# Rounding of a feed-forward's weights moved from its start into the attention before it, in a four-layer language-model tower on one core

## The chip, the cores and the metric

The kernel runs on one core of one Trainium2 chip, as one program launched once. The metric is the device time of that core in microseconds; lower is better. Layers are counted from 1 in the text (layer 3 has the prefix L2 in the code and l2 or f2 in tile names; the trace prints the feed-forward's tiles with f_).

## What is computed

The reference takes 4 x 512 token numbers, looks up rows of 256 numbers and runs four layers, each an attention and a feed-forward behind a layer norm, with a residual sum. Layer 3, cut to what matters here:

```
h = h + attention(layernorm(h))     # 8 heads of 64, causal, relative bias, then Wo + bo
x = layernorm(h)
gate = fp4(x) @ fp4(w_gate).T       # w_gate, w_up: 704 x 256
y    = fp4(x) @ fp4(w_up).T
h = h + fp4(silu(gate) * y) @ fp4(w_down).T     # w_down: 256 x 704
# fp4(x): per block of 16 numbers scale = max(max|x| / 6, 1e-12);
# x / scale goes to the nearest of 0, .5, 1, 1.5, 2, 3, 4, 6 with its sign; times scale
```

So the three weight matrices are rounded too, and that depends on nothing but the weights.

## The kernel before, in words

The activations `h` stay in on-chip memory as 16 tiles of 128 rows x 256 (4 batches of 4 tiles). Every stage is a block in which each engine has its own instruction list, written by hand in its order; engines meet only through semaphores, and a block ends when all engines have ended theirs. DMAs of the stages in question are issued from SP's queue.

**Attention of layer 3** (`attend_rows`, used by layer 1 too with other options). A stage before it has left keys `k_all`, queries `q_all` (16 planes of 512 columns each, four per batch) and values `v_all` (16 tiles of 8 heads x 64). Work goes by pairs of heads p = 0 .. 15, four per batch (`PB`), in `TURNS` turns t of `NS` = 3 steps j, software-pipelined: in turn t TensorE scores pair t (two groups of scores per step, L1399), transposes the probabilities of pair t - 1 (L1422) and multiplies those of pair t - 2 with the values (`weigh`, L1443, at j = 1); from turn 6 on it also projects one finished tile of output per turn at j = 0 (L1457). Scores and projected output share four slots of PSUM and go round in them; a slot is free again when VectorE has taken it. The transposes share two slots, copied out in turns by ScalarE (L1495) and VectorE (L1541). VectorE's list per step: add the bias to two groups of scores and take their maximum (L1527), one copy (L1541); at j = 0 also the inverse of the sums (L1548), the addition of an output tile to `h` (L1561) and the statistics of the tile before (L110); at j = 2 the product that finishes pair t - 2 (`finish`, L1553). ScalarE takes the exponentials (L1485) behind VectorE's additions; the first transpose of a turn waits for all exponentials of the pair before. GpSimd adds the output bias to `h` at the start and spreads the inverses once a turn (L1388). SP only loads Wo and the bias. The keys of batch 0 are read last in turn 3, the values of batch b in turn 4b + 5.

**Feed-forward of layer 3** (`ffn2`). SP waits for two memsets of GpSimd that clear the last, half filled tiles of gate and up, and fetches the three matrices into `rg`, `ru`, `rd` (128 x 1536, 1536 and 1408) in five DMAs. VectorE finishes the moments of the layer norm, waits for all five DMAs, and rounds matrix by matrix in place with `cut_fp4` (L2528): nine passes, each waiting for the one before it:

```
c(dve.tensor_reduce(top, v, AX.X, ALU.max, apply_absolute_value=True))
...
c(dve.tensor_tensor(x, x, magic, ALU.add))
c(dve.tensor_tensor(x, x, magic, ALU.subtract))
return dve.tensor_tensor(v, v, bcast(top, 2, shape), ALU.mult)
```

TensorE then turns the weights in 14 groups (8 for gate and up, of 4 and 2 blocks by turns; 6 for down, of 2 blocks) into two slots of PSUM, each group waiting for its matrix (`w_cut`) and its slot, and ScalarE copies each group out (L2695). ScalarE's list begins with the root for the layer norm, the normalised tiles 0 and 1 (L2681), then the 14 copies, then the lift (half of the rounding, L2687) of tile 0. Behind that 16 tiles go through a pipeline in which VectorE rounds activations, TensorE makes the two products of each tile with the gate and up weights (L2760) and the product with the down weights (L2769).

`program` frees keys, queries and values of attention before `ffn2` begins, and clears all semaphores in between.

Of the kernel before, what the change touches and what calls it, by code (L numbers as in the profile page):

```python
# [14 lines left out]
F32 = mybir.dt.float32  # L15
BF16 = mybir.dt.bfloat16
I32 = mybir.dt.int32
# [6 lines left out]
P = 128  # L24
# [1256 lines left out]
                        turn_x(b + 1)  # L1281


def attend_rows(nc, tag, h, ident, stats, v_all, q_all, k_all, table, w, a):

# [40 lines left out]
    with ExitStack() as stack:  # L1326
# [19 lines left out]
        weighed, inverted, finished = s.sem("weighed"), s.sem("inverted"), s.sem("finished")  # L1346
        widened = s.sem("widened")

        loads = [(wo[:], w["wo"])]
        if has_bo:  # L1350
            loads.append((bo[:], w["bo"]))
# [11 lines left out]
        with nc.Block() as block:  # L1363

            @block.sync
            def _(sp):
                for to, src in loads:
                    sp.dma_start(to, src).then_inc(ready, 16)

            @block.gpsimd  # L1370
            def _(pool):
# [142 lines left out]
            @block.vector  # L1514
            def _(dve):
                def add(p, k):
                    n, u = score_no[p, k], k % 2
                    if p == 0 and k == 0 and window:
                        dve.wait_ge(masked, 3)
                    if k == 0 and p >= 2:  # L1520
                        dve.wait_ge(turned, (N + 1) * (p - 2) + N)
                        dve.wait_ge(exped, 8 * (p - 1))
                    dve.wait_ge(scored, 2 * NS * p + k + 1)
                    at = 0
                    for qb in STEPS[k // 2]:
# [36 lines left out]

                def statistics(i):
                    dve.wait_ge(taken, output_no[i] + 1)
                    collect(dve, stats, h, i)

                waiting = None
                for t in range(TURNS):
                    for j in range(NS):
                        if t < NP:  # L1570
                            add(t, 2 * j)
                            add(t, 2 * j + 1)
                        if 0 <= t - 1 < NP:
                            copy(t - 1, 2 * j + 1)
                        if j == 0 and 0 <= t - 1 < NP:
                            invert(t - 1)
                        if j == NS - 1 and 0 <= t - 2 < NP:
                            finish(t - 2)
                        if t * NS + j in output_at:
# [980 lines left out]
    return dve.scalar_tensor_tensor(out=x, in0=magic, scalar=-MAGIC / 2, in1=x, op0=ALU.mult, op1=ALU.add)  # L2560


def ffn2(nc, h, ident, stats, a):
    HID = 704
    IT = (HID + P - 1) // P
    LAST = HID - (IT - 1) * P
    BIG = 1536
    with ExitStack() as stack:
        s = Space(nc, stack, "f2")
        norm = Norm(s, stats)  # L2570
        rg, ru, rd = s.sb("rg", [P, IT, D]), s.sb("ru", [P, IT, D]), s.sb("rd", [P, KT, HID])
        wg, wu, wd = s.sb("wg", [P, KT, HID]), s.sb("wu", [P, KT, HID]), s.sb("wd", [P, IT, D])
        top, inv, magic = s.sb("top", [P, BIG // 16]), s.sb("inv", [P, BIG // 16]), s.sb("magic", [P, BIG])
        less = s.sb("less", [P, NT])
# [4 lines left out]
        ready, blank, w_chain, w_cut, w_turned, w_copied = (s.sem("loaded"), s.sem("blank"), s.sem("w_chain"),  # L2579
                                                            s.sem("w_cut"), s.sem("w_turned"), s.sem("w_copied"))  # L2580
# [19 lines left out]

        with nc.Block() as block:

            @block.sync
            def _(sp):
                sp.wait_ge(blank, 2)
                for t, n in ((rg, "L2_wgate"), (ru, "L2_wup")):
                    sp.dma_start(t[:, 0:IT - 1, :], a[n][0:(IT - 1) * P, :].rearrange(
                        "(o p) d -> p o d", p=P)).then_inc(ready, 16)
                    sp.dma_start(t[0:LAST, IT - 1, :], a[n][(IT - 1) * P:HID, :]).then_inc(ready, 16)
                sp.dma_start(rd[:], a["L2_wdown"].rearrange("(o p) d -> p o d", p=P)).then_inc(ready, 16)  # L2610

            @block.gpsimd
            def _(pool):

                for t in (rg, ru):
                    pool.memset(t[:, IT - 1, :], 0.0).then_inc(blank, 1)
                pool.memset(half[:], MAGIC / 2).then_inc(half_set, 1)

            @block.vector
            def _(dve):  # L2620
                norm.moments(dve)
                dve.scalar_tensor_tensor(out=less[:], in0=norm.mean[:], scalar=-1.0, in1=norm.rstd[:], op0=ALU.mult,
                                         op1=ALU.mult).then_inc(less_ready, 1)
                dve.wait_ge(ready, 16 * 5)
                c = Chain(dve, w_chain)
                for n, t in enumerate((rg, ru, rd)):
                    x = t[:].rearrange("p a b -> p (a b)")
                    m = x.shape[1]
                    cut_fp4(dve, c, x, m // 16, top[:, 0:m // 16], inv[:, 0:m // 16], magic[:, 0:m]).then_inc(w_cut, 1)
                    dve.wait_ge(w_cut, n + 1)  # L2630

                c = Chain(dve, chain)

                def multiply(i):
# [88 lines left out]
            @block.tensor  # L2723
            def _(pe):
                for g, (blocks, dst, rows) in enumerate(groups):
                    pe.wait_ge(w_cut, min(g // 4, 2) + 1)
                    if g >= 2:
                        pe.wait_ge(w_copied, g - 1)
                    for src, at, cols, out_rows in blocks:
# [315 lines left out]
def program(nc, a, out):  # L3045

    Space.used.clear()
    with ExitStack() as stack:
# [40 lines left out]
        with nc.sbuf_tensor("bias_table", [P, 8, SEQ], F32) as table:  # L3089
            ffn1(nc, h, ident, stats, a, bias_dram, table)  # L3090
            clear_semaphores(nc)
            with nc.sbuf_tensor("l2_v", [P, NT, 8, 64], F32) as v_all, \
                    nc.sbuf_tensor("l2_q", [P, NT, SEQ], F32) as q_all, \
                    nc.sbuf_tensor("l2_k", [P, NT, SEQ], F32) as k_all:
                project_rows(nc, "l2p", h, ident, stats, v_all, q_all, k_all,
                             dict(wq=a["L2_wq"], wk=a["L2_wk"], wv=a["L2_wv"], q_scale=0.125, w1=a["L3_wfc"],
                                  w2=a["L3_wproj"]), wq3)
                attend_rows(nc, "l2a", h, ident, stats, v_all, q_all, k_all, table,
                            dict(wo=a["L2_wo"], bo=a["L2_bo"].to_broadcast([P, D])), dict(units=8, window=False))
        clear_semaphores(nc)  # L3100
        ffn2(nc, h, ident, stats, a)
# [107 lines left out]
```

## Time and profile before

| what | us |
|---|---|
| three timed runs | 1882.55, 1886.21, 1886.40 |
| their median | 1886.21 |
| the profiled execution's own time | 1880.41 |
| its span, first to last instruction | 1878.5 |
| attention of layer 3, first score to last statistics | 1077.0 to 1259.9 |
| feed-forward of layer 3, start to the last copy of its weights | 1260.7 to 1309.1 |
| mean granted clock of TensorE, as a share of full speed | 0.892 |

Over the span TensorE is busy for 1483.6 us, VectorE for 1294.1, ScalarE for 1036.1 and GpSimd for 215.5. In the profile's rows PE is TensorE (PEld its weight loads), DVE VectorE, ACT ScalarE, POOL GpSimd, SP the queue that issues DMAs; L12 is line 12 of the kernel. A timeline row gives the start, the duration, the engine, the line and the operation with its output and inputs, how many of them were merged (x8), and in brackets how long the engine sat idle before it and what released it. The clock is 1.00 at 2.4 GHz and 0.50 at 1.2 GHz; between them it is a mean.

### The profile page before, as it was taken

Reading aid. Unit: us, or ns where it says so; the run is one execution under the profiler, and the core shown is the slowest. Engines: PE = TensorE matmul, PEld = TensorE weight load, DVE = VectorE, ACT = ScalarE, POOL = GpSimd, SP = SyncE. Lnnn points to the kernel's source line nnn. Section 1 sums busy time; section 2 is a strip of 40 time slices with the busy share of each in tenths; the row PEclk is TensorE's granted clock in tenths of the full one; section 3 lists DMA queues with packets and bytes.
Section 4 is the critical chain, followed back from the end, with each engine's and each line's share of the span. In section 5 each row is a group of like instructions: output and inputs, shape, how many; then the busy total and the mean of one; then the engine's idle time right before and its main releaser. Section 6 shows DMA issues by size and latency. Waiting matters only on the chain. (4 is left out here: it accounts for less than half of the span.)

```text
span 1878.5 us, 24230 instructions
## 1 busy us (share of the span) xinstructions
PE 1483.6 (79%) x8555; PEld 881.1 (47%) x8568; DVE 1294.1 (69%) x2422; ACT 1036.1 (55%) x1980; POOL 215.5 (11%) x485
## 2 busy tenths in 40 slices
PE   3496557989999998797089989972899766998697
PEld 2364233435555554443074446651566433554365
DVE  5665895468988885748842356648899566774686
ACT  5374893526666666449713366631343552666796
POOL 3000000003323233000000020000000003332000
PEclk9688677979999999799599989995999887999899
DMA  5000002742323210200001000010000182620000
GB/s 104 1 7 15 1 1 88 241 135 64 84 75 90 70 37 2 95 1 0 1 16 63 13 2 1 1 36 11 1 1 1 63 192 59 98 42 2 1 18 29
DMA packets 48715, 82.66 MB, mean 44 GB/s; under 512 B 12284, under 2 KB 35580, under 8 KB 46500
## 3 DMA queue, kind: packets, MB, share of 16 engines
q1 hardware_dynamic: 27764, 58.83, 12.4%
q10 hardware_dynamic: 20064, 20.19, 3.3%
q0 software_dynamic: 768, 2.10, 0.9%
q8 instruction: 69, 1.13, 0.3%
q14 instruction: 50, 0.41, 0.1%
HBM read 59.56 MB, written 21.39 MB: 43 GB/s over the span
## 5 line engine op out<-in xcount | busy, mean ns | idle before, releaser
L954 ACT ACTIVATE l1a_pt<-l1a_st_ps 128x384 f32<-128x384 f32 (+1 forms) x384 | 179.1, 531 | 115.9 <-PE l1a_st_ps L859 114.1
L1028 DVE TENSOR_REDUCE l1a_top<-l1a_s_ps 128x2 f32<-128x768 f32 (+3 forms) x256 | 199.7, 819 | 37.4 <-PE l1a_s_ps L839 33.6
L803 POOL TENSOR_SCALAR_AFFINE_SELECT l1a_pt<-l1a_pt 128x256 f32<-128x256 f32 x256 | 101.3, 409 | 483.5 <-ACT l1a_pt L954 483.5
L954 ACT ACTIVATE l3a_pt<-l3a_st_ps 128x384 f32<-128x384 f32 (+1 forms) x192 | 90.2, 535 | 61.3 <-PE l3a_st_ps L859 60.0
L859 PE MATMUL l1a_st_ps<-l_qs,l_ks 98*128 98x512 bf16 (+3 forms) x512 | 114.2, 304 | 11.2 <-ACT l1a_pt L954 10.1
L833 PE MATMUL l1a_s_ps<-l_ks,l_qs 96*128 96x384 bf16 (+3 forms) x512 | 110.3, 320 | 12.2 <-PEq L211 5.1
L1028 DVE TENSOR_REDUCE l3a_top<-l3a_s_ps 128x2 f32<-128x768 f32 (+3 forms) x128 | 99.4, 820 | 26.0 <-PE l3a_s_ps L839 25.8
L874 PE MATMUL l1a_o_ps<-l1a_pt,l_v 128*32 128x512 f32 (+3 forms) x1024 | 82.8, 442 | 5.1 <-DVE l1a_o L1062 5.1
L1527 DVE CUSTOM_DVE_ANT_0 l2a_probs<-l2a_s_ps,bias_table 128x512 f32<-128x512 f32 (+3 forms) x128 | 56.1, 487 | 38.6 <-PE l2a_s_ps L1399 38.2
L833 PE MATMUL l3a_s_ps<-l_ks,l_qs 96*128 96x384 bf16 (+3 forms) x256 | 53.9, 314 | 26.9 <-PEq L411 22.1
L1485 ACT ACTIVATE l2a_probs<-l2a_probs,l2a_top 128x512 f32<-128x512 f32 (+3 forms) x128 | 70.0, 550 | 0.6 <-DVE l2a_top L1527 0.6
L833 PEld LDWEIGHTS l1a_s_ps<-l_ks,l_qs 96*128 96x128 bf16 x512 | 44.5, 102 | 54.3 <-issue 18.4
L2518 PE MATMUL f_f_ps<-f_w_down,f_pool_a 128*128 128x256 f32 x96 | 23.4, 408 | 53.8 <-DVE f_pool_a L2325 53.8
L839 PE MATMUL l1a_s_ps<-masks,ident_bf 128*128 128x128 bf16 (+1 forms) x384 | 64.4, 251 | 0.0
L803 POOL TENSOR_SCALAR_AFFINE_SELECT l3a_pt<-l3a_pt 128x256 f32<-128x256 f32 x128 | 50.5, 407 | 100.4 <-ACT l3a_pt L954 100.4
L360 PE MATMUL l1p_f_ps<-l1p_xt,l1p_w 128*128 128x512 f32 x128 | 58.4, 614 | 0.7 <-ACT l1p_xt L282 0.7
L859 PEld LDWEIGHTS l1a_st_ps<-l_qs,l_ks 98*128 98x128 bf16 x512 | 43.8, 97 | 32.1 <-ACT l1a_pt L954 19.6
L859 PE MATMUL l3a_st_ps<-l_qs,l_ks 98*128 98x128 bf16 (+3 forms) x256 | 56.2, 304 | 3.1 <-ACT l3a_pt L954 2.2
L1495 ACT ACTIVATE l2a_pt<-l2a_t_ps 128x384 f32<-128x384 f32 (+1 forms) x48 | 25.2, 525 | 59.0 <-PE l2a_t_ps L1422 59.0
L3003 PE MATMUL f_f_ps<-l_w1q,f_xpart 128*128 128x512 bf16 x184 | 46.0, 403 | 12.3 <-ACT f_hid L2931 8.8
L110 DVE BATCH_NORM_STATS2 row_stats<-h 128x6 f32<-128x256 f32 x128 | 51.8, 418 | 5.4 <-ACT h L1760 4.9
L1422 PE MATMUL l2a_t_ps<-ident,l2a_probs 128*128 128x128 f32 x320 | 48.0, 291 | 7.4 <-ACT l2a_probs L1485 7.4
(492 smaller groups left out, 3612.0 us busy)
## 6 DMA issues: line engine op xcount, KB each, us to landing
l_ks<-k SPq DMA_DIRECT2D x192, 64.0 KB, 2.2
l_qs<-q SPq DMA_DIRECT2D x192, 64.0 KB, 2.2
q<-l1p_parts ACTq DMA_DIRECT2D x16, 384.0 KB, 3.6
k<-l1p_parts ACTq DMA_DIRECT2D x16, 384.0 KB, 2.9
l_ks<-k SPq DMA_DIRECT2D x48, 128.0 KB, 5.2
l_qs<-q SPq DMA_DIRECT2D x48, 128.0 KB, 7.6
q<-l3p_parts ACTq DMA_DIRECT2D x8, 384.0 KB, 4.0
k<-l3p_parts ACTq DMA_DIRECT2D x8, 384.0 KB, 5.2
```

Of the source, the lines that this page charges most:

```text
L110: return dve.bn_stats(stats[:, i, :], h[:, i, :])
L360: ins = pe.matmul(f_ps[:, n % 4, :], wm[f // 2][:, k, f % 2 * P:(f % 2 + 1) * P], xt[:, b % 2, k, :], start=(k == 0), stop=(k == KT - 1))
L803: pool.affine_select(out=tiles, in_=tiles, compare_op=ALU.is_ge, fill=0.0, base=0, pattern=[[0, 2], [1, P]], channel_multiplier=-1).then_i ...
L833: ins = pe.matmul(s_ps[:, slot + u, lo:hi], qs[0:ROWS, at[0], at[1], qb * P:(qb + 1) * P], ks[0:ROWS, at[0], at[1], 0:hi - lo], start=(k = ...
L839: ins = pe.matmul(s_ps[:, slot + u, lo:hi].rearrange("p (a q) -> p a q", q=P), ident_bf[:], bcast(masks[:, 0, :], 1, [P, (hi - lo) // P, P ...
L859: ins = pe.matmul(st_ps[:, n % 3, lo:lo + (TPB - kb) * P], ks[0:ROWS + 2, at[0], at[1], kb * P:(kb + 1) * P], qs[0:ROWS + 2, at[0], at[1], ...
L874: ins = pe.matmul(o_ps[n * STRIP:n * STRIP + E, kb * P:SEQ], v_all[:, b * TPB + kb, head, :], pt[:, p % NB, n % 2, OFF[kb]:OFF[kb] + (TPB ...
L954: act.activation(pt[:, p % NB, i % 2, lo:hi], st_ps[:, n % 3, 0:hi - lo], ACT.Exp).then_inc(exped, 1)
L1028: ins = dve.tensor_reduce(col[:, :, qb], s_ps[:, slot:slot + 2, lo:hi], AX.X, ALU.max, negate=True)
L1422: ins = pe.transpose(t_ps[:, slot, at:at + P], probs[:, (2 * p + u) % 4, lo:lo + P], ident[:])
L1485: act.activation(row, row, ACT.Exp, bias=top[:, p % 2, u, qb:qb + 1], scale=-1.0, accum_out=sums[:, p % 4, u, qb:qb + 1]).then_inc(exped, 1)
L1527: ins = dve.tensor_tensor_reduce(out=probs[:, (2 * p + u) % 4, OFF[qb]:OFF[qb] + NK[qb]], in0=s_ps[:, n % 4, at:at + NK[qb]], in1=table[:, ...
```

## The change

A new class `Gated` gives the three raw weight matrices places in what finished batches of attention have left: gate in the keys of batch 0, up in the values of batch 0, down in the values of batch 1; the block maxima and their inverses in the rest of batch 0's keys, and the mask's room in the keys of batch 1. SP fetches gate when all pairs of batch 0 have been scored, up when their products with the values are done, down when those of batch 1 are. VectorE rounds them in 15 steps of attention, five steps per matrix, from turn 8, j = 1 to turn 13, j = 0, each ahead of the step's other work. The rounding uses a shorter formula with another mask (as for the activations), again in nine instructions. Fetching, clearing and rounding go from `ffn2`; its transposes no longer wait for rounding. Keys and values stay allocated until `ffn2` has ended, queries do not, and the bias table stays too.

```diff
+class Gated:
+    HID = 704
...
+        self.places = [k[0][:, 0:self.IT * D], v[0][:, 0:self.IT * D], v[1][:, 0:KT * self.HID]]
+        self.small, self.room = k[0][:, self.IT * D:], k[1]
...
 attend_rows, SP:
+                if gated:
+                    sp.wait_ge(scored, N * PB)
+                    for to, src in gated.moves(0):
+                        sp.dma_start(to, src).then_inc(rough[0], 16)
+                    sp.wait_ge(weighed, PB)
+                    for to, src in gated.moves(1):
+                        sp.dma_start(to, src).then_inc(rough[1], 16)
+                    sp.wait_ge(weighed, 2 * PB)
+                    for to, src in gated.moves(2):
+                        sp.dma_start(to, src).then_inc(rough[2], 16)
 attend_rows, VectorE:
+                def round_weights(n, step):
+                    x, v, back, shape = gated.flat(n), gated.blocks(n), gated.top(n), gated.shape(n)
+                    if step == 0:
+                        dve.wait_ge(rough[n], 16 * len(gated.moves(n)))
+                        side(dve.tensor_reduce(back, v, AX.X, ALU.max, apply_absolute_value=True))
+                        side(dve.tensor_scalar(back, back, 1.0 / 6, 1e-12, ALU.mult, ALU.max))
+                        side(dve.reciprocal(gated.inv(n), back))
+                    elif step == 1:
+                        side(dve.scalar_tensor_tensor(out=v, in0=v, scalar=BELOW, in1=bcast(gated.inv(n), 2, shape),
+                                                      op0=ALU.mult, op1=ALU.mult))
+                        side(dve.tensor_scalar(gated.magic(n).bitcast(I32), x.bitcast(I32), BINADES, None,
+                                               ALU.bitwise_and))
+                    elif step == 2:
+                        side(dve.scalar_tensor_tensor(out=x, in0=gated.magic(n), scalar=MAGIC / 2, in1=x, op0=ALU.mult,
+                                                      op1=ALU.add))
+                    elif step == 3:
+                        side(dve.scalar_tensor_tensor(out=x, in0=gated.magic(n), scalar=-MAGIC / 2, in1=x, op0=ALU.mult,
+                                                      op1=ALU.add))
+                        side(dve.tensor_scalar(x, x, MAGIC / 2, -MAGIC / 2, ALU.add, ALU.add))
+                    else:
+                        side(dve.tensor_tensor(v, v, bcast(back, 2, shape), ALU.mult))
+
+                FIRST, STEPS_EACH = 2 * PB * NS + 1, 5
...
+                        turn_no = t * NS + j - FIRST
+                        if gated and 0 <= turn_no < 3 * STEPS_EACH:
+                            round_weights(turn_no // STEPS_EACH, turn_no % STEPS_EACH)
                         if t < NP:
                             add(t, 2 * j)
                             add(t, 2 * j + 1)
 ffn2:
-                dve.wait_ge(ready, 16 * 5)
-                c = Chain(dve, w_chain)
-                for n, t in enumerate((rg, ru, rd)):
...
-                    cut_fp4(dve, c, x, m // 16, top[:, 0:m // 16], inv[:, 0:m // 16], magic[:, 0:m]).then_inc(w_cut, 1)
-                    dve.wait_ge(w_cut, n + 1)
...
-                    pe.wait_ge(w_cut, min(g // 4, 2) + 1)
```

`side` is a chain: after each of its instructions VectorE waits until that one has finished, as before.

## Rows read from the trace of the kernel before

**Rows 1.** The page's header and the tenths busy in 40 slices of the span.

```profile
span 1878.5 us, 24230 instructions
...
PE   3496557989999998797089989972899766998697
...
DVE  5665895468988885748842356648899566774686
```

**Rows 2.** The view by stretches: us, busy time per engine, clock, DMA share, GB/s.

```profile
1158.80:1211.30 52.50, 50.74 (x321) 31.63 (x322) 32.83 (x117) 32.00 (x100) 3.08 (x5) 1.00 0.00 1
1260.70:1270.05 9.35, 0.00 (x0) 0.00 (x0) 1.83 (x10) 2.57 (x4) 0.61 (x3) 0.56 0.75 231
1270.05:1305.13 35.08, 6.45 (x24) 4.43 (x24) 34.15 (x27) 3.36 (x8) 0.00 (x0) 0.50 0.00 0
```

**Rows 3.** Timeline of VectorE in attention: start, us, engine, line, operation, idle before.

```profile
1166.81 0.56 DVE L1541 COPY l2a_pt<-l2a_t_ps 128x384 f32<-128x384 f32 x1 [0.43 <-PE l2a_t_ps L1422]
...
1168.54 0.42 DVE L1561 TENSOR_TENSOR h<-h,l2a_s_ps 128x256 f32<-128x256 f32 x1 [1.06 <-PE l2a_s_ps L1457]
...
1173.38 0.42 DVE L1527 CUSTOM_DVE_ANT_0 l2a_probs<-l2a_s_ps,bias_table 128x256 f32<-128x256 f32 x1 [2.43 <-PE l2a_s_ps L1399]
...
1179.03 0.42 DVE L1561 TENSOR_TENSOR h<-h,l2a_s_ps 128x256 f32<-128x256 f32 x1 [1.06 <-PE l2a_s_ps L1457]
```

**Rows 4.** Timeline of VectorE at the start of the feed-forward.

```profile
1262.90 0.17 DVE L2622 SCALAR_TENSOR_TENSOR f_less<-f_ln_mean,f_ln_rstd 128x16 f32<-128x16 f32 x1
...
1270.05 1.75 DVE L2533 TENSOR_REDUCE f_top<-f_rg 128x96 f32<-128x1536 f32 x1 [6.97 <-DMA f_rd<-in_L_wdown]
...
1272.87 1.76 DVE L2536 SCALAR_TENSOR_TENSOR f_rg<-f_rg,f_inv 128x1536 f32<-128x1536 f32 x1
...
1275.66 0.96 DVE L2538 TENSOR_SCALAR f_magic<-f_magic 128x1536 f32<-128x1536 f32 x1
...
1276.65 1.76 DVE L2539 TENSOR_TENSOR f_rg<-f_rg,f_magic 128x1536 f32<-128x1536 f32 x1
...
1294.01 1.62 DVE L2533 TENSOR_REDUCE f_top<-f_rd 128x88 f32<-128x1408 f32 x1
...
1305.13 0.42 DVE L2554 TENSOR_REDUCE f_tops<-f_both 128x16 f32<-128x256 f32 x1
```

**Rows 5.** Timeline of ScalarE at the start of the feed-forward.

```profile
1263.11 1.09 ACT L2681 ACTIVATE f_both<-h,f_less,f_ln_rstd 128x256 f32<-128x256 f32 x2 [0.53 <-DVE f_less L2622]
...
1283.20 0.84 ACT L2695 ACTIVATE f_wg<-f_t_ps 128x512 f32<-128x512 f32 x2 [19.00 <-PE f_t_ps L2731]
...
1285.07 0.84 ACT L2695 ACTIVATE f_wg<-f_t_ps 128x512 f32<-128x512 f32 x2 [1.02 <-PE f_t_ps L2731]
...
1305.88 0.81 ACT L2695 ACTIVATE f_wd<-f_t_ps 128x256 f32<-128x256 f32 x2 [7.99 <-PE f_t_ps L2731]
...
1308.33 0.80 ACT L2695 ACTIVATE f_wd<-f_t_ps 128x256 f32<-128x256 f32 x2 [0.41 <-PE f_t_ps L2731]
```

**Rows 6.** Timeline of VectorE and TensorE around a turn's first transposes.

```profile
1174.29 0.28 DVE L1527 CUSTOM_DVE_ANT_0 l2a_probs<-l2a_s_ps,bias_table 128x128 f32<-128x128 f32 x1
...
1176.16 1.03 PE L1422 MATMUL l2a_t_ps<-ident,l2a_probs 128*128 128x128 f32 x7 [0.35 <-ACT l2a_probs L1485]
```

**Rows 7.** TensorE's clock: a stretch of an earlier stage; products of the feed-forward.

```profile
241.00:251.00 10.00, 7.15 (x35) 3.39 (x32) 9.62 (x22) 9.00 (x12) 0.00 (x0) 0.66 0.00 0
...
1311.27 5.06 PE L2760 MATMUL f_g_ps<-f_wg,f_xt 128*128 128x512 f32 x8 [0.47 <-ACT f_xt L2702]
...
1321.19 2.63 PE L2760 MATMUL f_g_ps<-f_wg,f_xt 128*128 128x512 f32 x8 [0.47 <-ACT f_xt L2702]
...
1328.72 0.44 PE L2742 MATMUL f_x_ps<-ident,f_both 128*128 128x128 f32 x2 [2.53 <-DVE f_both L2669]
...
1329.64 4.31 PE L2760 MATMUL f_g_ps<-f_wg,f_xt 128*128 128x512 f32 x8
```

**Rows 8.** DMA issues of the three matrices: the slowest to land.

```profile
f_rd<-in_L_wdown SPq DMA_DIRECT2D x1, 704.0 KB, 6.5
```

More of the change, by code:

```diff
@@ L1281, in _, with __init__, rows, moves @@
                         turn_x(b + 1)
-def attend_rows(nc, tag, h, ident, stats, v_all, q_all, k_all, table, w, a):
+class Gated:
+    HID = 704
+    IT = (HID + P - 1) // P
+    LAST = HID - (IT - 1) * P
+    def __init__(self, k_all, v_all, a):
+        self.a = a
+        k = [k_all[:, TPB * b:TPB * (b + 1), :].rearrange("p t c -> p (t c)") for b in range(2)]
+        v = [v_all[:, TPB * b:TPB * (b + 1)].rearrange("p t h e -> p (t h e)") for b in range(2)]
+        self.places = [k[0][:, 0:self.IT * D], v[0][:, 0:self.IT * D], v[1][:, 0:KT * self.HID]]
+        self.small, self.room = k[0][:, self.IT * D:], k[1]
+    def rows(self, n):
+        return self.places[n].rearrange("p (o d) -> p o d", d=D if n < 2 else self.HID)
+    def moves(self, n):
+        x = self.rows(n)
+        if n == 2:
+            return [(x, self.a["L2_wdown"].rearrange("(o p) d -> p o d", p=P))]
+        src, full = self.a[("L2_wgate", "L2_wup")[n]], (self.IT - 1) * P
+        return [(x[:, 0:self.IT - 1, :], src[0:full, :].rearrange("(o p) d -> p o d", p=P)),
+                (x[0:self.LAST, self.IT - 1, :], src[full:self.HID, :])]
+    def flat(self, n):
+        return self.places[n]
+    def blocks(self, n):
+        return self.places[n].rearrange("p (b e) -> p b e", e=16)
+    def count(self, n):
+        return self.places[n].shape[1] // 16
+    def shape(self, n):
+        return [P, self.count(n), 16]
+    def top(self, n):
+        return self.small[:, 0:self.count(n)]
+    def inv(self, n):
+        return self.small[:, P:P + self.count(n)]
+    def magic(self, n):
+        return self.room[:, 0:self.places[n].shape[1]]
+def attend_rows(nc, tag, h, ident, stats, v_all, q_all, k_all, table, w, a, gated=None):
     U, d, dv = a["units"], 64, 64
@@ L1347, in attend_rows @@
         widened = s.sem("widened")
+        rough, rounding = ([s.sem(f"rough{n}") for n in range(3)], s.sem("rounding")) if gated else (None, None)
         loads = [(wo[:], w["wo"])]
@@ L1565, in statistics @@
                     collect(dve, stats, h, i)
+                side = Chain(dve, rounding)
+                def round_weights(n, step):
[20 more added lines that the diff above has]
+                FIRST, STEPS_EACH = 2 * PB * NS + 1, 5
                 waiting = None
@@ L2560, in round_fp4, with ffn2 @@
     return dve.scalar_tensor_tensor(out=x, in0=magic, scalar=-MAGIC / 2, in1=x, op0=ALU.mult, op1=ALU.add)
[L2563 to L2567, printed above, removed]
+def ffn2(nc, h, ident, stats, gated):
+    HID, IT, LAST = gated.HID, gated.IT, gated.LAST
+    BIG = HID + D
     with ExitStack() as stack:
@@ L2570, in ffn2 @@
         norm = Norm(s, stats)
-        rg, ru, rd = s.sb("rg", [P, IT, D]), s.sb("ru", [P, IT, D]), s.sb("rd", [P, KT, HID])
+        rg, ru, rd = [gated.rows(n) for n in range(3)]
         wg, wu, wd = s.sb("wg", [P, KT, HID]), s.sb("wu", [P, KT, HID]), s.sb("wd", [P, IT, D])
@@ L2578, in ffn2 @@
         t_ps, x_ps, y_ps = s.ps("t_ps", [P, 2, SEQ]), s.ps("x_ps", [P, SEQ]), s.ps("y_ps", [P, SEQ])
-        ready, blank, w_chain, w_cut, w_turned, w_copied = (s.sem("loaded"), s.sem("blank"), s.sem("w_chain"),
-                                                            s.sem("w_cut"), s.sem("w_turned"), s.sem("w_copied"))
+        w_turned, w_copied = s.sem("w_turned"), s.sem("w_copied")
         chain, cut_done, x_turned, xt_ready = s.sem("chain"), s.sem("cut_done"), s.sem("x_turned"), s.sem("xt_ready")
@@ L2601, in ffn2 @@
         with nc.Block() as block:
[L2603 to L2610, printed above, removed]
             @block.gpsimd
             def _(pool):
-                for t in (rg, ru):
-                    pool.memset(t[:, IT - 1, :], 0.0).then_inc(blank, 1)
                 pool.memset(half[:], MAGIC / 2).then_inc(half_set, 1)
@@ L2623, in _ @@
                                          op1=ALU.mult).then_inc(less_ready, 1)
-                dve.wait_ge(ready, 16 * 5)
-                c = Chain(dve, w_chain)
-                for n, t in enumerate((rg, ru, rd)):
-                    x = t[:].rearrange("p a b -> p (a b)")
-                    m = x.shape[1]
-                    cut_fp4(dve, c, x, m // 16, top[:, 0:m // 16], inv[:, 0:m // 16], magic[:, 0:m]).then_inc(w_cut, 1)
-                    dve.wait_ge(w_cut, n + 1)
                 c = Chain(dve, chain)
@@ L3091, in program @@
             clear_semaphores(nc)
[L3092 to L3101, printed above, removed]
+            with nc.sbuf_tensor("l2_v", [P, NT, 8, 64], F32) as v_all, nc.sbuf_tensor("l2_k", [P, NT, SEQ], F32) as k_all:
+                gated = Gated(k_all, v_all, a)
+                with nc.sbuf_tensor("l2_q", [P, NT, SEQ], F32) as q_all:
+                    project_rows(nc, "l2p", h, ident, stats, v_all, q_all, k_all,
+                                 dict(wq=a["L2_wq"], wk=a["L2_wk"], wv=a["L2_wv"], q_scale=0.125, w1=a["L3_wfc"],
+                                      w2=a["L3_wproj"]), wq3)
+                    attend_rows(nc, "l2a", h, ident, stats, v_all, q_all, k_all, table,
+                                dict(wo=a["L2_wo"], bo=a["L2_bo"].to_broadcast([P, D])), dict(units=8, window=False),
+                                gated)
+                clear_semaphores(nc)
+                ffn2(nc, h, ident, stats, gated)
         q, k = parts("q3", D), parts("k3", D)
```

## The prediction

> **What bounds the kernel now.** I read the page's slices first [rows 1]: TensorE shows 7 to 9 tenths nearly everywhere behind the first quarter, but 2 in the 28th slice (1268 to 1315 us), where the feed-forward of layer 3 begins, while VectorE shows 8. Then the view by stretches [rows 2]. It has two regimes side by side. In the 52.5 us of attention into which the change puts work, TensorE is busy for 50.74 us at the full clock: it is the bound, VectorE is busy for 32.83. From 1260.7 on that turns round: first the DMA engines work (0.75 of them over 9.35 us), then VectorE alone for 35.08 us (34.15 busy), TensorE 6.45 of them, at half the clock. Last, timelines. VectorE's in attention [rows 3] repeats every 10.49 us (1168.54 to 1179.03: one turn, that is one pair of heads in three steps j) with three idle times, 0.43, 1.06 and 2.43 us, all for TensorE. The feed-forward's start [rows 4] shows 6.97 us of waiting for the three matrices and then nine passes on each.
>
> **Part 1, what the start of the feed-forward loses.** Today the normalising factor is there at 1263.07 and two tiles are normalised until 1264.20 [rows 4, 5]; the passes run from 1270.05 to 1305.13, which is 35.08 us; the 14 groups of weights are turned on TensorE and copied on ScalarE as each matrix is done, the last copy ending at 1309.13 [rows 5]. Everything behind hangs on that copy: the lift of the first tile stands behind it in ScalarE's queue. After the change a group waits only for its predecessors. ScalarE's order stays: root, two tiles, then copies, so copies begin at 1264.20. A gate or up pair of groups takes 1.87 us (1283.20 to 1285.07), a down pair 1.23 (two from 1305.88 to 1308.33), all at 0.50 clock. Four of the first and three of the second, less the last one's idle tail (0.42), are 4 x 1.87 + 3 x 1.23 - 0.42 = 10.75; 11 with a little for the change of kind. Copies end at 1275.2 in place of 1309.13: 33.9 us gained. At the full clock the part of a pair that is not copying (1.87 - 0.84 = 1.03) could at most halve, 7 x 0.5 = 3.5 more, and the first gate product would take 2.63 instead of 5.06 us [rows 7], 2.4 more. So the gain lies between 33.9 and 39.8. TensorE turns two groups at once, then waits for ScalarE's first copies at 1264.20, and today its clock is nearly all of that time at the low level (mean 0.56 from 1260.7 to 1270.05). I expect most of the turning at the low clock, a rise towards its end, and take **35.5**. The first tile's own rounding (some 2.6 us of passes on VectorE) starts at 1263.7 and ends under the copies. The five issues on SP cost nothing where they go: SP has no other work in attention behind its first loads, and the DMA share is 0.00 there. The two memsets go without replacement; the last tile's transposes read 64 rows only, so nothing that was blank is used.
>
> **Part 2, what attention pays.** The passes stay nine per matrix, on the same shapes. By the change's five steps, start to start [rows 4], gate and up cost 2.82 (reduction and two small ones), 2.79 (scaling and masking), 1.79, 2.79 (one long pass and one of 0.99) and 1.79, together 11.98 each; down took 11.12 (1294.01 to 1305.13), its last step about 1.66. The sum is the 35.08 from above. They go ahead of the scores' additions in 15 consecutive steps, from turn 8, j = 1 (1158.8) to turn 13, j = 0 (1211.3): five turns of 10.49.
>
> VectorE is idle for 3.92 us per turn [rows 3], so 19.6 of the 35.08 us fit. Does its lateness reach TensorE? At once: TensorE's first transposes of a turn wait for the exponentials of the turn before and already idle 0.35 us for them [rows 6], and these follow VectorE's last addition (it ends at 1174.57, they start at 1176.16). The other way round VectorE will find its inputs ready: scores run four slots ahead, and additions, odd copies and the output's addition stand behind a pass that is about as long as their waits of now. So in turns 9 to 12 VectorE does not idle, and a turn lasts its own 10.49 - 3.92 = 6.57 us plus three steps of passes. Turn 8: 2.82 + 2.79 less the 2.43 idle, 3.18 lost. Turns 9 to 12: 35.08 - 5.61 - 1.66 = 27.81 of passes less 4 x 3.92 = 15.68, 12.13 lost. Turn 13: 1.66 against 0.43 + 1.06 and the next 2.43, nothing. Loss **15.3 us**. GpSimd's one copy per turn (3.08 us busy in the stretch) is needed a turn later. Behind VectorE's new waits for transfers everything of its queue would stand, but they should never last: the gate matrix is asked for when batch 0 has been scored, four turns (40 us) before its first pass, the down matrix when turn 9's products are done, two turns before, and the slowest transfer landed in 6.5 us [rows 8].
>
> **The clock** is the term that no row prices in this place; TensorE will idle about 3 us per turn. In the feed-forward an idle 2.53 us was followed by eight products that took 4.31 us where the same eight took 2.63 [rows 7], so a fall costs 1.7 us of TensorE's time, and up to 2.4 (5.06 against 2.63). TensorE has some 3 us to spare per turn, but not right after the exponentials: the products for the output end about 4.5 us after VectorE's last addition (1174.57 to 1179.03), and VectorE will take them after its own work of that time (4.46 less the idle 0.43 and 1.06, 2.97) and a step of passes (1.79 to 2.82), 4.8 to 5.8 us after it [rows 3, 6]. A fall just there makes VectorE wait about 1 us. The ends are nothing and 5 x 2.4 = 12. The nearest row is the one from 241 to 251 us: VectorE 96% busy, TensorE 72%, mean clock 0.66 [rows 7]; there the clock swings and VectorE stays full all the same. I take **3.5**. The Trainium skill ("TensorE: Matmul & The Clock Gate", section "HAM oscillation") says that a loop in which TensorE idles every time round can start each round cold and pay that anew each time. By that rule the five turns would pay 8.5 (at 1.7) to 12 (at 2.4) in place of 3.5, which is rival A; the trace agrees on the fall and does not show it on the path.
>
> **Sum.** -35.5 + 15.3 + 3.5 = -16.7. Against the profiled execution (1880.41 us, span 1878.5) that is 1863.7. The median of the runs, 1886.21, is 5.8 above it, so I give 1886.2 - 16.7 = **1869.5**. The forecast's own range: gain 34 to 39, loss 13 (some lateness absorbed) to 24, so -26 to -10, 1860 to 1876.
>
> **Rivals.**
> A. Every turn pays a fall of the clock in full on the path, and one more is paid behind the stretch: 6 x 2.4 = 14.4 on top of 15.3, -35.5 + 29.7 = -5.8, **1880**. For: the 2.53 us stall and its 4.31. Against: the stretch at 241.
> B. Slower: the clock stays low through the five turns, since TensorE's work never runs long enough at a time to end it. Its place is turns 9 to 12 and its neighbours, its price TensorE's 50.74 / 5 = 10.15 us per turn at half speed, 20.3: five turns then cost 5 x (20.3 - 10.49) = 49, and -35.5 + 49 = +13.5, **1900**. It decides once attention loses more than 35.5 us: a turn of 17.6 us, a mean clock under 10.15 / 17.6 = 0.58. For: from 1270 to 1305 the clock was 0.50 throughout. Against: TensorE was nearly idle then, and after 5.06 us of products in a row it was fast again; each turn has 10 us of work.
> C. The passes hide better: TensorE works ahead before it stalls, and the short steps fit. Loss 10 rather than 19, gain 36, -26, **1860**. Against: the 0.35 us idle for the exponentials shows no lead at that point.
> D. The change does not do what it says at the feed-forward's end: turning and copying, not the rounding, then set the pace, and pairs that no longer wait for VectorE take twice their rows, 22 us for 11. The gain is 24.5, -24.5 + 18.8 = -5.7, **1880.5**. Against: the pairs of now are already limited by TensorE and ScalarE alone.
>
> **Chances.** Forecast 0.66, A 0.13, B 0.04, C 0.12, D 0.05. The likeliest gives 1869.5. The range takes in the centres of A and C with a margin, B is left out: 1858 to 1881. Two tenths of a percent, 3.8 us, is about what a measurement of this kernel can tell from no change. Faster takes the forecast, C and most of A and D: 0.91. Same, the rest of A and D: 0.05. Slower, B: 0.04.
>
> **What the changed profile must show.** (1) The transposes of weights start within 1 us of the feed-forward's block, and the last copy ends 13 to 15 us behind the block's start, where it was 48. (2) Attention's turns 9 to 12 take 12.9 to 14.5 us each, VectorE over 95% busy, TensorE's idle time released by the exponentials. (3) Turns before 8 and after 13 last 10.49 us as now. (4) The mean clock in the stretch is 0.8 to 1.0. (5) VectorE never waits for a transfer in attention. The prediction is wrong if turns are longer than 15 us with VectorE idle (A, B), if they are near 11 (C), or if the last copy ends over 20 us into the feed-forward (D).

## The result and the profile after

The changed kernel takes 1866.83 us (median of four runs, 1864.99 to 1867.62), the kernel before 1885.45 beside it (1882.55 to 1886.40). The ratio is 0.9902, 95% interval 0.9887 to 0.9917: 18.6 us faster, where 16.7 were forecast (1869.5 us; range 1858 to 1881). The two profiled executions lie only 12.8 us apart (1880.41 and 1867.62). The program behind the last copy of a weight is the same code in both kernels and took 569.4 us in one and 573.6 in the other; over the ten traces of this case it took 568.2 to 576.3. So the traces below give the parts of the change, and the medians its sum.

The page of the changed kernel, as [rows 1]:

```profile
span 1865.1 us, 24231 instructions
...
PE   3496557989999999698098979897998748998797
...
DVE  5666896458988895758942356963998557784586
```

The 28th slice, 2 for TensorE and 8 for VectorE before, is now 7 and 3; the 26th, 9 and 6 before, is 8 and 9. The work went from a place where nothing else ran to one where TensorE did. The view by stretches (columns as in [rows 2]) has both sides of it, first the turns with passes, then the feed-forward from its start to the last copy of a weight:

```profile
1158.11:1228.03 69.92, 59.11 (x322) 36.77 (x323) 65.53 (x143) 33.68 (x100) 3.08 (x5) 0.88 0.03 11
1278.30:1291.46 13.16, 9.36 (x36) 5.85 (x36) 4.10 (x16) 8.11 (x19) 0.10 (x1) 0.52 0.01 1
```

The five turns from the output addition of turn 8 to that of turn 13 take 69.92 us (52.43 before); VectorE is busy in 65.53 of them, TensorE, the bound before, in 59.11 at a mean clock of 0.88. The start of the feed-forward takes 13.16 us, where it was 48.44 (1260.69 to 1309.13). These are the two sides of the change: 35.3 us gained, 17.5 lost, 17.8 together. The line of VectorE that adds an output tile, once per turn, gives the length of each, as [rows 3]:

```profile
1158.11 0.42 DVE L1623 TENSOR_TENSOR h<-h,l2a_s_ps 128x256 f32<-128x256 f32 x1 [1.06 <-PE l2a_s_ps L1519]
...
1172.88 0.42 DVE L1623 TENSOR_TENSOR h<-h,l2a_s_ps 128x256 f32<-128x256 f32 x1 [1.10 <-PE l2a_s_ps L1519]
...
1186.72 0.42 DVE L1623 TENSOR_TENSOR h<-h,l2a_s_ps 128x256 f32<-128x256 f32 x1 [0.17 <-PE l2a_s_ps L1519]
...
1200.65 0.42 DVE L1623 TENSOR_TENSOR h<-h,l2a_s_ps 128x256 f32<-128x256 f32 x1 [0.29 <-PE l2a_s_ps L1519]
...
1214.43 0.42 DVE L1623 TENSOR_TENSOR h<-h,l2a_s_ps 128x256 f32<-128x256 f32 x1 [0.49 <-PE l2a_s_ps L1519]
...
1228.03 0.42 DVE L1623 TENSOR_TENSOR h<-h,l2a_s_ps 128x256 f32<-128x256 f32 x1 [1.42 <-PE l2a_s_ps L1519]
...
1238.51 0.42 DVE L1623 TENSOR_TENSOR h<-h,l2a_s_ps 128x256 f32<-128x256 f32 x1 [1.06 <-PE l2a_s_ps L1519]
```

The differences are 14.77, 13.84, 13.93, 13.78 and 13.60 us, then 10.48 again. VectorE's waits for the output's products, 1.06 in every turn before, shrink to 0.17 to 0.49 in the middle turns. The view of waits shows who waits now, from the output addition of turn 9 to that of turn 12 (us in total, times, longest):

```profile
ACT l2a_probs L1547 <- DVE l2a_top L1589: 15.4, 9, 2.3
PE l2a_t_ps L1484 <- ACT l2a_probs L1547: 6.0, 3, 2.0
DVE h L1623 <- PE l2a_s_ps L1519: 1.6, 3, 1.1
```

ScalarE waits for VectorE's maxima and TensorE for ScalarE's exponentials, up to 2.0 us at a time, where it was 0.35 [rows 6]; over all five turns TensorE's five waits are 3.04, 1.98, 2.04, 1.96 and 1.78 us. One turn of it, from the timeline of VectorE and TensorE:

```profile
1187.39 1.74 DVE L1639 SCALAR_TENSOR_TENSOR l_v<-l_v,l_k 128x1536 f32<-128x1536 f32 x1
...
1189.17 0.96 DVE L1641 TENSOR_SCALAR l_k<-l_v 128x1536 int32<-128x1536 int32 x1
...
1196.10 1.11 PE L1484 MATMUL l2a_t_ps<-ident,l2a_probs 128*128 128x128 f32 x7 [2.04 <-ACT l2a_probs L1547]
...
1197.01 3.53 PE L1519 MATMUL l2a_s_ps<-l2a_wo,l_q 128*128 128x256 f32 x8
```

Two passes, 2.8 us together, stand ahead of a step's additions; TensorE later idles 2.04 us, and the eight products for the output that follow take 3.53 us.

### The profile page after: what moved, and what is told of

Same layout as the page of the kernel before. It is cut to its first block and busy times, and to the rows that moved or that the text cites. A ratio compares the mean times of both kernels' runs of the same rounds, so it can differ in the third digit from the quotient of the medians.

```text
span 1865.1 us, 24231 instructions
## 1 busy us (share of the span) xinstructions
PE 1499.8 (80%) x8555; PEld 888.3 (48%) x8568; DVE 1293.2 (69%) x2422; ACT 1037.2 (56%) x1980; POOL 215.7 (12%) x483
## 5 line engine op out<-in xcount | busy, mean ns | idle before, releaser
L833 PE MATMUL l3a_s_ps<-l_ks,l_qs 96*128 96x384 bf16 (+3 forms) x256 | 58.2, 335 | 21.3 <-PEq L411 19.3
L833 PEld LDWEIGHTS l1a_s_ps<-l_ks,l_qs 96*128 96x128 bf16 x512 | 44.4, 101 | 54.1 <-issue 17.4
```

Of the source, the lines that this page charges most:

```text
L833: ins = pe.matmul(s_ps[:, slot + u, lo:hi], qs[0:ROWS, at[0], at[1], qb * P:(qb + 1) * P], ks[0:ROWS, at[0], at[1], 0:hi - lo], start=(k = ...
```

## The experiments

My theory: a gain of 35.3 us in the feed-forward, less VectorE's overload in five turns, less a few us for TensorE's clock. Rivals: the clock on the path in every turn (A); the place of the passes ahead of the additions; costs of the transfers themselves. The time of the kernel before is given as it ran beside each experiment. Lengths of attention are compared by the 15 intervals between the 16 output additions: 121.71 us in the kernel before, 139.20 in the changed one.

**Without the passes.**

```diff
-                        if gated and 0 <= turn_no < 3 * STEPS_EACH:
-                            round_weights(turn_no // STEPS_EACH, turn_no % STEPS_EACH)
...
+                if gated:
+                    for n in range(3):
+                        dve.wait_ge(rough[n], 16 * len(gated.moves(n)))
```

> The changed kernel without the 27 rounding instructions: the three matrices are fetched during attention and used unrounded (the rounding of the weights is left out). My theory says the change is a gain of 35.3 us at the start of the feed-forward less a loss in attention that comes from the passes alone. Then this run is 35 us under the kernel before, about 1850.0, every turn of attention lasts 10.49 us, and no fall of TensorE's clock is left in turns 8 to 13. Rival, the transfers or the longer life of keys and values cost something by themselves: turns 4 to 10 longer than 10.49 and the total above 1853. Rival, the feed-forward gained less than 30: total above 1855.

1851.03 us against 1887.18 of the kernel before, ratio 0.981 (0.9793 to 0.9826), 36 us. The first row is attention, the second the feed-forward's start:

```profile
1161.00:1213.00 52.00, 50.23 (x320) 31.28 (x316) 32.64 (x115) 31.81 (x100) 3.07 (x5) 1.00 0.04 15
1263.55:1276.71 13.16, 9.16 (x36) 5.81 (x36) 4.09 (x16) 8.10 (x19) 0.10 (x1) 0.57 0.01 1
```

All these turns last 10.49 us, TensorE is busy for 50.23 us of 52 at the full clock, though the down matrix (0.72 MB, issued at 1175.34) arrives in this stretch, and the start takes 13.16 us as in the changed kernel. Gate and up are issued at 1116.78 and 1133.39, and the turns there are as long as before too (8.76 and 10.49 us). So what the changed kernel loses in attention comes from the passes, and transfers and places are free.

**The fetch alone.** As above, with `cut_fp4` of the kernel before kept at the start of the feed-forward, on matrices that are already there.

```diff
+                c = Chain(dve, w_chain)
+                for n in range(3):
+                    x = gated.flat(n)
+                    m = x.shape[1]
+                    cut_fp4(dve, c, x, m // 16, top[:, 0:m // 16], inv[:, 0:m // 16], magic[:, 0:m]).then_inc(w_cut, 1)
+                    dve.wait_ge(w_cut, n + 1)
...
                 for g, (blocks, dst, rows) in enumerate(groups):
+                    pe.wait_ge(w_cut, min(g // 4, 2) + 1)
```

> One part of the change alone: the three matrices are fetched during attention into the finished keys and values, but rounded where they were, at the start of the feed-forward, with the nine passes of before. Theory: the 6.97 us that VectorE waited for the transfers go and the 35.08 us of passes stay, so 7 us under the kernel before, 1878.5. Rival, the wait was not the transfers' own but partly the block's start: 4 to 5 us. Rival, early transfers disturb attention: less than 4 us.

1877.84 us against 1887.18, ratio 0.9956 (0.9942 to 0.9971): 9.3 us between the medians, 8.3 by the ratio. VectorE's first pass follows the layer norm's last instruction at once, and ScalarE's last copies follow 38 us later:

```profile
1265.04 0.17 DVE L2698 SCALAR_TENSOR_TENSOR f_less<-f_ln_mean,f_ln_rstd 128x16 f32<-128x16 f32 x1
1265.13 1.74 DVE L2624 TENSOR_REDUCE f_top<-l_k 128x96 f32<-128x1536 f32 x1
...
1303.40 0.80 ACT L2769 ACTIVATE f_wd<-f_t_ps 128x256 f32<-128x256 f32 x2 [0.42 <-PE f_t_ps L2805]
```

From the block's start (1262.98) to the last copy (1304.20) it is 41.22 us, 7.2 less than before; turns are 10.49. The wait of 6.97 us was the transfers' own. The rounding's share of the gain is 41.2 - 13.2 = 28 us, less than its 35 us of passes, since turning and copying then set the pace.

**Passes at half the rate.** The same 15 steps in every second step of attention.

```diff
-                        if gated and 0 <= turn_no < 3 * STEPS_EACH:
-                            round_weights(turn_no // STEPS_EACH, turn_no % STEPS_EACH)
+                        if gated and turn_no % 2 == 0 and 0 <= turn_no < 6 * STEPS_EACH:
+                            round_weights(turn_no // 2 // STEPS_EACH, turn_no // 2 % STEPS_EACH)
```

> The same 15 steps of passes, but in every second step of attention: turns 8 to 17 in place of 8 to 13, 1.5 steps or about 3.5 us per turn, against 3.92 us idle of VectorE. Theory (VectorE's overload makes the loss): the 15.3 us go, what is left is 0.4 us where a step of 2.8 us meets the idle 2.43, and one or two us in the last turns: total loss 2 to 5, 31 to 33 us under the kernel before, about 1853. Rival (the place ahead of the additions makes the loss, since each pass holds up the exponentials): every step still costs a good part of itself, loss 12 or more, 1862 or above.

1856.33 us against 1887.18, ratio 0.9838 (0.9817 to 0.986), 30.8 us, just under the 31 to 33 that I expected. The stretch of turns with passes, and two rows of VectorE in it:

```profile
1162.00:1251.00 89.00, 84.36 (x537) 52.86 (x537) 80.24 (x207) 51.64 (x158) 4.91 (x8) 1.00 0.03 9
...
1173.81 0.37 DVE L1623 TENSOR_TENSOR h<-h,l2a_s_ps 128x256 f32<-128x256 f32 x1
...
1183.41 0.42 DVE L1623 TENSOR_TENSOR h<-h,l2a_s_ps 128x256 f32<-128x256 f32 x1 [1.06 <-PE l2a_s_ps L1519]
```

VectorE is busy for 80.24 us of 89, and yet the mean clock is 1.00 and the 15 intervals are 124.2 us together, 2.5 over before. The median is 5.3 us above that without passes; in the two traces what is more than the 2.5 lies ahead of the first output addition (1.2) and behind the last copy of a weight (3.2), where executions vary. The turns differ (11.80 then 9.60, 10.77 then 10.44): a pass that makes one turn late is caught up in the next, which a VectorE without idle time cannot do. All passes stand ahead of additions as before; their place does not cost 15 us, their number per turn does.

**Passes behind the step's own work.**

```diff
                         if gated and 0 <= turn_no < 3 * STEPS_EACH:
                             round_weights(turn_no // STEPS_EACH, turn_no % STEPS_EACH)
...
 (moved from ahead of add(t, 2 * j) to behind add_output and statistics)
```

> The same 15 steps of passes in the same steps of attention, but each behind the step's own additions and copy in place of ahead of them. Theory: VectorE has more work than TensorE in these turns, so the order within a turn does not matter: turns 9 to 12 of 13.5 to 14.0 us, attention 15 to 18 us over before, total within 1.5 us of the changed kernel. Rival: ahead of the additions a pass holds up the exponentials, behind them it does not: attention 10 us or less over before, total 6 us or more under the changed kernel.

1867.40 us (ratio to the kernel before 0.9892, 0.9868 to 0.9916); the changed kernel beside it took 1868.47. Attention is 14.5 us over before, where I had written 15 to 18. The total came as the theory has it; the turns did not come as even as I had written:

```profile
1171.88 0.37 DVE L1623 TENSOR_TENSOR h<-h,l2a_s_ps 128x256 f32<-128x256 f32 x1
...
1185.72 0.42 DVE L1623 TENSOR_TENSOR h<-h,l2a_s_ps 128x256 f32<-128x256 f32 x1 [1.23 <-PE l2a_s_ps L1519]
...
1201.40 0.42 DVE L1623 TENSOR_TENSOR h<-h,l2a_s_ps 128x256 f32<-128x256 f32 x1 [2.01 <-PE l2a_s_ps L1519]
```

They are 11.91, 13.84, 15.68, 13.41 and 12.97 us; the third ends with a wait of 2.01 us of VectorE for TensorE. The order moves the loss between the turns and takes 3 us off it in this execution, which the totals, 1.1 us apart, don't resolve. It need not be the order itself: the clock of the five turns was 1.00, 0.88, 0.81, 0.97 and 1.00, so that some of the falls of the changed kernel are missing here.

**TensorE kept from idling.** Twelve transposes of the identity ahead of the wait for the exponentials in turns 9 to 13.

```diff
+                    if gated and k == 0 and 8 <= p <= 12:
+                        slot = bank(p, k)
+                        for _ in range(12):
+                            pe.transpose(t_ps[:, slot, 0:P], ident[:], ident[:])
                     if k == 0:
                         pe.wait_ge(exped, 8 * (p + 1))
```

> The changed kernel with 12 transposes of the identity (about 1.7 us, into a slot that is written anew behind them) on TensorE ahead of its wait for the exponentials in turns 9 to 13, so that it does not idle there. Theory: the clock's fall of once per turn goes; in the stretch that gives back only what VectorE waits for the output's products, about 0.2 to 0.5 us per turn, and behind the stretch the 1.7 us that the last fall costs while TensorE is the bound. Together 2 to 3 us under the changed kernel, about 1864.5. Rival, the clock costs 2.4 us per turn on the path: 10 us or more under it, 1857. Rival, the fall costs nothing: no difference in the turns.

The median was 1866.56 us, no different from the changed kernel, but one of its four runs, the profiled one, took 1859.21 and shows this (a stretch of five turns, then TensorE's timeline):

```profile
1159.01:1225.19 66.18, 57.48 (x382) 38.24 (x384) 65.12 (x143) 33.17 (x99) 2.52 (x5) 1.00 0.03 12
...
1194.73 1.53 PE L1480 MATMUL l2a_t_ps<-ident 128*128 128x128 f32 x12 [1.17 <-DVE l2a_pt L1607]
...
1196.86 1.89 PE L1523 MATMUL l2a_s_ps<-l2a_wo,l_q 128*128 128x256 f32 x8
```

The clock is 1.00, the output's products take 1.89 us in place of 3.53, and the turns 13.67, 13.59, 13.51, 13.15 and 12.26, 3.7 us less together than 69.92. That is not all by which this execution is shorter than the changed kernel's (1867.62): behind the last copy of a weight it took 568.2 us and that one 573.6, in the same code. To see what is left of the 3.7 us, both kernels ran again side by side:

> The changed kernel once more, as the yardstick for the two others on the same chip. Theory: 18 us under the kernel before, the granted clock falls about once per turn in turns 8 to 13, and the output additions of turns 6 to 21 span 17.5 us more than before. Rival: which turns have a fall depends on the execution, so that this span varies by more than 1 us.

> The kernel with 12 transposes of the identity per turn once more, since its profiled execution had spent 3.8 us less in attention while its median was that of the changed kernel. Theory: the clock costs 3 to 4 us there, and in the median of more rounds it is 2 to 5 us under the changed kernel of this call. Rival: the profiled execution was a lucky one, the median is within 1 us of the changed kernel and the traced attention is again longer than 15 us over before.

The changed kernel: 1868.47 us (1865.75 to 1871.16), 17.9 under the kernel before, the turns in its trace 14.75, 13.79, 13.94, 13.78, 13.60, attention 17.4 us over before: repeated within 0.1 us. The filled one: 1864.12 (1862.43 to 1869.07), attention 14.7 us over, with one fall of the clock left, in the interval that ends with turn 12's output addition (14.08 us, mean clock 0.88). So the five turns are 3.7 us shorter where no fall is left and 2.7 where one is; the totals, 4.4 us apart with runs that overlap, agree without proving it.

**Passes where VectorE is idle.** Long passes cut in two halves; from turn 5 on two halves behind the copy of j = 1, one ahead of the output's addition.

```diff
+                        if j == 1 and 5 <= t <= 17:
+                            fill(t, 2.45 if t < 17 else 1.5)
                         if j == NS - 1 and 0 <= t - 2 < NP:
                             finish(t - 2)
+                        if j == 0 and t >= 6:
+                            fill(t, 1.06 if t < 18 else 2.1)
                         if t * NS + j in output_at:
                             add_output(output_at[t * NS + j])
...
+                def fill(t, budget):
+                    while done[0] < len(todo) and todo[done[0]][0] <= budget and (done[0] < needs_room or t >= 8):
+                        budget -= todo[done[0]][0]
+                        todo[done[0]][1]()
+                        done[0] += 1
```

Here `todo` holds the passes in order with their us: 0.99 for each half and for the one-scalar passes, 0.25 and 0.78 for the small ones; gate's and up's maxima and scaling come first, since only the rest needs the room in batch 1's keys.

> The passes placed by VectorE's idle time: long ones cut in two halves of about 0.99 us, two of them behind the copy of j = 1 (2.43 us idle follow) and one ahead of the addition of an output tile (1.06 us idle), from turn 5 on for what needs only the matrix itself and from turn 8 on for the rest, ending in turn 18. Theory: nothing of the rounding is left on the path but the handing over between instructions; turns last 10.49 to 10.7 us, the clock does not fall, and the total is 34 to 35 us under the kernel before, about 1851. It should equal the run without passes to within 2 us. Rival, each pass costs part of itself wherever it stands (on-chip memory or hand-over): 5 us or more above the run without passes.

1850.59 us against 1885.42, ratio 0.982 (0.9794 to 0.9845), some 34 us: 16 us under the changed kernel and equal, within what runs vary, to the run without any rounding (1851.03). The same 52 us of attention as there, and a few rows of one turn:

```profile
1161.00:1213.00 52.00, 50.18 (x319) 31.14 (x319) 45.57 (x130) 31.55 (x99) 5.90 (x5) 1.00 0.04 15
...
1192.10 0.91 DVE L1685 TENSOR_TENSOR l_k<-l_k 128x768 f32<-128x768 f32 x1
...
1192.25 1.23 POOL L1450 COPY l2a_wide<-l2a_inv 128x512 f32<-128x512 f32 x1 [9.30 <-DVE l2a_inv L1610]
...
1193.28 0.42 DVE L1623 TENSOR_TENSOR h<-h,l2a_s_ps 128x256 f32<-128x256 f32 x1 [0.27 <-PE l2a_s_ps L1519]
...
1195.58 0.95 DVE L1691 TENSOR_SCALAR l_k<-l_v 128x1536 int32<-128x1536 int32 x1
...
1196.57 0.96 DVE L1681 SCALAR_TENSOR_TENSOR l_v<-l_k,l_v 128x768 f32<-128x768 f32 x1
...
1198.20 0.42 DVE L1589 CUSTOM_DVE_ANT_0 l2a_probs<-l2a_s_ps,bias_table 128x256 f32<-128x256 f32 x1 [0.68 <-PE l2a_s_ps L1461]
```

TensorE is busy for 50.18 us (50.23 without passes), VectorE for 45.57 in place of 32.64. The 15 intervals are 122.1 us together, 0.4 over before. VectorE still waits for TensorE (0.68 us behind two pieces), the sign that they fitted. Three things differ from the changed kernel at once, the number of passes per turn, their size and their place; by the run at half the rate the number alone brings the loss from 17.5 to 2.5 us. The other 2 us are owed to size, place and four more turns together, which no run tells apart.

## Why the prediction was right

**Part 1, the start of the feed-forward**: 35.5 us taken, 35.3 measured (48.44 - 13.16 = 35.28; 13 to 15 us forecast for the block). The timeline of the changed kernel, as [rows 5]:

```profile
1278.34 1.14 PE L2797 MATMUL f_t_ps<-ident,l_k 128*128 128x128 f32 x6 [2.12 <-PEq L81]
...
1281.57 0.79 ACT L2762 ACTIVATE f_wg<-f_t_ps 128x512 f32<-128x512 f32 x2
...
1283.35 0.84 ACT L2762 ACTIVATE f_wg<-f_t_ps 128x512 f32<-128x512 f32 x2 [0.99 <-PE f_t_ps L2797]
...
1285.15 0.84 ACT L2762 ACTIVATE f_wu<-f_t_ps 128x512 f32<-128x512 f32 x2 [0.96 <-PE f_t_ps L2797]
...
1286.95 0.84 ACT L2762 ACTIVATE f_wu<-f_t_ps 128x512 f32<-128x512 f32 x2 [0.96 <-PE f_t_ps L2797]
...
1288.33 0.81 ACT L2762 ACTIVATE f_wd<-f_t_ps 128x256 f32<-128x256 f32 x2 [0.54 <-PE f_t_ps L2797]
...
1289.49 0.81 ACT L2762 ACTIVATE f_wd<-f_t_ps 128x256 f32<-128x256 f32 x2 [0.35 <-PE f_t_ps L2797]
...
1290.65 0.81 ACT L2762 ACTIVATE f_wd<-f_t_ps 128x256 f32<-128x256 f32 x2 [0.35 <-PE f_t_ps L2797]
...
1293.60 5.06 PE L2826 MATMUL f_g_ps<-f_wg,f_xt 128*128 128x512 f32 x8 [0.47 <-ACT f_xt L2769]
```

Two groups are turned at once (1278.34), and the first copies follow the second normalised tile. The pairs take 1.80 us (1283.35 to 1285.15) where 1.87 had been read, and 1.16 for 1.23; the transposes have no wait for the rounding any more, and whether it is that was not tried. The low clock stays (mean 0.52) and the first gate product takes the same 5.06 us: the early rise for which I had added 1.6 us did not come. Three smaller things made up for it. The copies begin 3.27 us into the block, where 3.50 had been read; the pairs are faster; and where up changes to down a pair takes 1.38 us (1286.95 to 1288.33), while the sum had 1.87 there and 0.25 on top. That the two cancelled is luck. Rival D is out.

**Part 2, the overload**: 15.3 us computed, 13.7 measured with the clock held (filled, 135.45 - 121.71). The mechanism is the one stated: a VectorE that is full (65.12 us of 66.18 with the clock held), TensorE waiting for exponentials, no wait for a transfer, turns before and after untouched. One sign was only half met: VectorE was to be over 95% busy in turns 9 to 12, and in the changed kernel it was for 97, 97, 95 and 89% of the intervals from turn 9's output addition on. What was mis-sized is VectorE's own time in a turn, 6.57 us by its idle gaps: with steps of 7.40 us a turn of the filled kernel lasts 13.67 and 13.59, not 13.97, so it was about 6.2 to 6.3, 0.3 too much five times. A part of it is how an idle time is counted: from the end of the instruction before, while an instruction that need not wait starts a little ahead of that end (in the filled kernel the next one starts 0.61 us behind the start of a copy of 0.69 us). The run at half the rate shows that it was overload and not place.

**The clock**: 3.5 us taken, 3.7 measured (69.92 - 66.18). It falls once in each of the five turns (mean 0.87 to 0.89 between output additions), behind idle times of TensorE of 1.78 to 3.04 us. The Trainium skill ("TensorE: Matmul & The Clock Gate", section "HAM oscillation") describes a loop in which TensorE idles every time round and starts each round at the low clock; the trace agrees. A fall makes the eight products 1.50 to 1.64 us slower (3.39 to 3.53 against 1.89). By that rule alone, paid in full, it would have been 8.5 to 12 us with the prices of the prediction, and 7.5 to 8.2 with these. What came onto the path is less: the intervals are 1.10, 0.25, 0.42, 0.63 and 1.34 us longer than in the filled kernel. Which ones are dear follows from the step of passes that VectorE makes between its last addition of scores in one turn and the output addition of the next, here for the output additions of turns 9 and 13 (changed kernel) and turn 10 (filled kernel):

```profile
1168.10 1.75 DVE L1644 SCALAR_TENSOR_TENSOR l_k<-l_k 128x1536 f32<-128x1536 f32 x1
...
1223.07 1.62 DVE L1651 TENSOR_TENSOR l_v<-l_v,l_k 128x1408 f32<-128x1408 f32 x1
...
1183.33 1.89 PE L1523 MATMUL l2a_s_ps<-l2a_wo,l_q 128*128 128x256 f32 x8
...
1186.27 0.37 DVE L1627 TENSOR_TENSOR h<-h,l2a_s_ps 128x256 f32<-128x256 f32 x1
```

In turns 9 and 13 this step is the short one, 1.8 and 1.7 us, and VectorE then waits 1.10 and 1.42 us for the slowed products. In turns 10, 11 and 12 the step takes 2.8, 2.8 and 2.6 us, and the waits are 0.17, 0.29 and 0.49. With the clock held, the products of turn 10 are done at 1185.22, 1.05 us before VectorE takes them, and a slower product eats that up first. So my reason held, down to the 4.8 and 5.8 us that I had given for a short and a long step. The size of 3.5 us was chosen between bounds and not added up; that it came so near is in part luck. Rival A needed 2.4 us in every turn and is out; so is B, the mean clock was 0.88 and not under 0.58. Rival C, passes that hide better, needed a loss near 10 us in place of 17.5, and a lead of TensorE; it had none.

The sum: -35.3 + 13.7 + 3.7 = -17.9 on the traces' own terms, with 18.6 between the medians; the rest is within what the runs vary. Against the forecast the three terms are off by 0.2, -1.6 and 0.2 us.

## What to carry to other kernels

When work is moved under another stage, count the idle time of the engine that takes it per turn of the loop, not over the stage: 35 us into 19.6 us of gaps cost about the difference, although the stage as a whole had room for all of it. Spread it over as many turns as its data allow: twice the turns brought the loss from 17.5 us to 2.5. Cut the pieces to the gaps as well, and the same work cost under 1 us. And price a clock fall by what the other engine's own work does not cover at the point where it takes the slowed result: here 1.10 and 1.42 us behind a short pass, 0.17 to 0.49 behind a long one.

## What the runs showed that was not expected

GpSimd's one copy per turn takes twice as long beside some passes of VectorE and not beside others. Without passes, by its line (min/median/max in ns):

```profile
L1450 POOL COPY l2a_wide<-l2a_inv x16: 599/613/614, 1098.0 to 1243.7; 128x512 f32<-128x512 f32 x16
```

and with the passes in the slots, where one of them begins 0.11 us behind the inverse, from the timelines of VectorE and GpSimd in three turns:

```profile
1150.11 0.90 DVE L1669 TENSOR_REDUCE l_k<-l_v 128x48 f32<-128x768 f32 x1
...
1150.25 0.61 POOL L1450 COPY l2a_wide<-l2a_inv 128x512 f32<-128x512 f32 x1 [9.93 <-DVE l2a_inv L1610]
...
1160.59 0.91 DVE L1676 SCALAR_TENSOR_TENSOR l_v<-l_v,l_k 128x768 f32<-128x768 f32 x1
...
1160.74 1.23 POOL L1450 COPY l2a_wide<-l2a_inv 128x512 f32<-128x512 f32 x1 [9.87 <-DVE l2a_inv L1610]
...
1213.08 0.91 DVE L1695 TENSOR_SCALAR l_v<-l_v 128x1536 f32<-128x1536 f32 x1
...
1213.22 1.23 POOL L1450 COPY l2a_wide<-l2a_inv 128x512 f32<-128x512 f32 x1 [9.26 <-DVE l2a_inv L1610]
```

Beside a reduction (one operand) the copy keeps its 0.61 us, both times that this occurs. Beside a pass with two on-chip operands it takes 1.17 to 1.23 in all seven cases, and ends 0.47 us after the pass in the two turns shown here and further up. Once the pass beside it has a single on-chip operand and is still no reduction (1213.08), and the copy takes 1.23 too; so the number of operands does not tell it alone. The Trainium skill names both kinds ("SBUF — State Buffer", section "SBUF: two separate sides": VectorE, in an instruction with two on-chip inputs or in a mode that uses both of its ports, and GpSimd share a pair of ports, and the one that starts first holds it to its end). The trace agrees for two operands; whether the pass at 1213.08 ran in such a mode no run shows. The run with the slots lost 0.4 us in its turns altogether, so these longer copies, which are needed only a turn later, cost next to nothing here; I had looked only at when the copy is needed, not at what could stretch it.
